# Weighted values of a row in one burst over two banks, a fourth bank for the first experts, loads on two queues, two tail items moved, and a new order of work

### Which function is being tuned?

```python
x = x + attn(moe(x, cond), W_qkv, ...)                 # banded scores without softmax, then layer norm
# cond2: 16 heads of 64, one shared key/value head, a null key and value in front
q = l2norm(xn @ Wq) * q_scale ; k = l2norm(k) * k_scale
sim = einsum('bhid,bjd->bhij', q, k) * 8 + attn_bias   # causal mask, row mask
attn = softmax(sim)
out = einsum('bhij,bjd->bhid', attn, v)                # the weighted values
z = ln(out @ Wout, g_out)
# ffn
h = silu(x@w1) * (x@w2) ; h = gelu(h@h1) ; h = gelu(h@h2) ; x = x + h @ w3
```

### What was edited?

`PV` becomes four items of a row each in place of eight of half a row: an item waits for all four `PT` copies of the row and for both T banks, then issues its four matmuls in one burst; ScalarE still copies half a row at a time. For group 0 the stage A items take their banks from a ring F of four, the three of M and the second of T, in place of M's three. The loads of `wt`, `wgT` and `condT` go to ScalarE's queue and those of `wg` and `wu` to SyncE's, ScalarE runs one small activation while it waits for data, and the constant it needs is made first. The second half of the first half group's third layer and its fourth layer (`l3` items 2 and 3, `l4`) move from the end of the last pass into the drain; `l3p` and `l4p` there are the same functions. All orders are new. Of the orders, TensorE's are shown here; those of the other engines differ in the same manner, with no item added or removed beyond these.

```diff
--- before.py
+++ after.py
@@ -52,131 +52,130 @@
     "pe start": """
-        rw.0 sim.0 exp.0 sim.1 exp.1 sim.2 exp.2-3 PT.0 sim.3 PT.1 exp.4 PV.0 sim.4 PT.2 down.0 sim.5 PT.3 qkv.0
-        scores.0 PV.1 mix.0 PT.4 sim.6 PT.5-6 sim.7 PV.2 z.0-1 PT.7 sim.8 z.2 sim.9 PT.8-9 xnT.0 PV.3 PT.10
-        sim.10 q.0-1 sim.11 kv.0 q.2 PT.11 q.3 PT.12 PV.4 qs.0-2 q.4-5 z.3 q.6 qs.3 PT.13 z.4 qs.4-5 PV.5-6 q.7
-        PT.14 kT.0 PT.15 qs.6 z.5 qs.7 PV.7 qst.0 z.6-7
+        sim.0 rw.0 sim.1 exp.0 sim.2 exp.1 sim.3 exp.2-3 PT.0-1 exp.4 PT.2 sim.4 down.0 sim.5 PT.3 qkv.0 PV.0
+        scores.0 PT.4-5 sim.6 mix.0 PT.6 sim.7 z.0-1 sim.8 PT.7 PV.1 PT.8 z.2-3 sim.9 PT.9 xnT.0 PT.10 sim.10
+        q.0 PT.11 q.1-2 sim.11 PV.2 kv.0 PT.12-13 q.3-4 z.4 qs.0-3 z.5 q.5-6 PT.14 q.7 PT.15 qs.4-7 PV.3 kT.0
+        qst.0 z.6-7
     """,
     "pe steady": """
-        sim.0 rw.0 exp.0-1 sim.1 exp.2-3 sim.2 exp.4 down.0 PT.0 sim.3 zT.0 PT.1 qkv.0 l1.0 sim.4 l1.1 PT.2 l1.2
-        PT.3 PV.0-1 l1.3 sim.5 scores.0 z.0 l2.0-1 PT.4 sim.6 l2.2 PT.5-6 l2.3 mix.0 sim.7 l3.0-1 PT.7 l3.2
-        sim.8 PV.2-3 sim.9 z.1 PT.8 xnT.0 l3.3 PT.9 kv.0 q.0 PT.10 sim.10 q.1 z.2-3 q.2 PT.11 sim.11 PV.4-5
-        qs.0-1 q.3 PT.12 q.4 z.4 q.5 PT.13 l4.0 q.6 PV.6 PT.14 qs.2-4 q.7 kT.0 PT.15 z.5 qs.5-7 PV.7 qst.0 z.6-7
+        rw.0 sim.0 exp.0-1 sim.1 exp.2-3 sim.2 exp.4 down.0 PT.0 zT.0 sim.3 qkv.0 PT.1 l1.0 PT.2 l1.1 PT.3
+        l1.2-3 sim.4 PV.0 sim.5 l2.0 scores.0 PT.4 l2.1-2 sim.6 PT.5 l2.3 mix.0 PT.6 sim.7 z.0 PT.7 l3.0 sim.8
+        PV.1 sim.9 z.1-2 PT.8 l3.1-2 PT.9-10 xnT.0 l3.3 kv.0 q.0 PT.11 q.1 sim.10 PV.2 sim.11 q.2 z.3 q.3 l4.0
+        q.4 qs.0-3 z.4 q.5 PT.12-13 q.6 kT.0 z.5 PT.14 q.7 PT.15 qs.4-7 PV.3 qst.0 z.6-7
     """,
     "pe seventh": """
-        rw.0 sim.0 exp.0-1 sim.1 exp.2-3 sim.2 exp.4 down.0 sim.3 zT.0 PT.0-1 qkv.0 PT.2 l1.0-1 PT.3 l1.2-3
-        sim.4 PV.0 scores.0 sim.5 PV.1 l2.0 sim.6 PT.4-5 z.0 PT.6 mix.0 sim.7 PV.2 l2.1 sim.8 l2.2 PT.7 z.1 l2.3
-        sim.9 PV.3 PT.8 xnT.0 l3.0 PT.9-10 kv.0 sim.10 l3.1 q.0 PT.11 q.1 sim.11 z.2 q.2 PV.4 q.3-4 z.3 qs.0-2
-        PT.12 q.5 PV.5 z.4 q.6-7 PT.13 qs.3-4 PT.14 qs.5 kT.0 z.5 PT.15 qs.6-7 PV.6 qst.0 PV.7 z.6-7
+        rw.0 exp.0 sim.0 exp.1-3 sim.1 exp.4 down.0 sim.2 PT.0 zT.0 PT.1 qkv.0 sim.3 l1.0-1 PT.2 l1.2-3 sim.4
+        scores.0 PT.3 sim.5 l2.0 PV.0 sim.6 mix.0 PT.4-5 z.0 PT.6 z.1 sim.7 l2.1 PT.7 sim.8 l2.2 PV.1 l2.3 PT.8
+        sim.9 z.2 PT.9 z.3 xnT.0 PT.10 l3.0 sim.10 kv.0 q.0 PT.11 q.1-2 sim.11 PV.2 qs.0-1 q.3 z.4 l3.1 PT.12
+        q.4-6 qs.2-4 PT.13-14 q.7 PT.15 z.5 qs.5-7 PV.3 qst.0 kT.0 z.6-7
     """,
     "pe last": """
-        sim.0 l3p.2 sim.1 l3p.3 sim.2 l4p.0 PT.0 zT.0 sim.3 PT.1 l1.0-1 sim.4 PT.2 l1.2-3 PV.0 sim.5 PT.3 l2.0-1
-        PT.4 l2.2 sim.6 PT.5 z.0 l2.3 sim.7 PV.1 PT.6 l3.0-1 PT.7 PV.2-3 z.1 sim.8 l3.2 z.2 sim.9 z.3 PT.8-9
-        l3.3 PT.10 sim.10 l4.0 PT.11 PV.4 sim.11 zTd.0 PV.5 z.4 l1d.0-1 PT.12 l1d.2-3 PT.13 z.5 l2d.0 PV.6 PT.14
-        l2d.1-3 z.6 l3d.0-1 PT.15 l3d.2-3 PV.7 l4d.0 z.7
+        sim.0 l3p.2 sim.1 l3p.3 sim.2 l4p.0 sim.3 PT.0 zT.0 PT.1 l1.0-1 sim.4 PT.2-3 l1.2-3 PV.0 sim.5 z.0
+        l2.0-1 sim.6 PT.4-5 z.1 l2.2-3 PT.6-7 l3.0 sim.7 PV.1 sim.8 z.2 l3.1 PT.8 l3.2 sim.9 PT.9-10 l3.3 z.3
+        sim.10 l4.0 PT.11 sim.11 zTd.0 PV.2 l1d.0 z.4 l1d.1 PT.12 l1d.2-3 PT.13 z.5 l2d.0-1 PT.14 l2d.2 PT.15
+        l2d.3 PV.3 z.6-7 l3d.0-1
     """,
     "pe drain": """
-        zT.0 l1.0-3 l2.0-3 l3.0-3 l4.0
+        l3p.2 zT.0 l3p.3 l1.0 l4p.0 l1.1-3 l2.0-3 l3.0-3 l4.0
     """,
...
     """,
     "sp last": """
-        l4p.0 l4.0 l4d.0
+        l4p.0 l4.0
     """,
     "sp drain": """
-        l4.0
+        l4p.0 l4.0
     """,
 }
 
@@ -217,16 +216,20 @@
 
 
 USES = {"rw": "M", "exp": "MMM", "down": "M", "qkv": "MMM", "scores": "M", "mix": "M", "xnT": "M",
-        "kv": "M", "q": "M", "ssq": "", "kT": "M", "sim": "SS", "PT": "T", "PV": "T", "zT": "M",
+        "kv": "M", "q": "M", "ssq": "", "kT": "M", "sim": "SS", "PT": "T", "PV": "TT", "zT": "M",
         "l1": "MM", "l2": "M", "l3": "M", "l4": "M"}
 BANKS = {"M": 3, "S": 2, "T": 2}
-
-
-def uses(step, k):
+RINGS = {ring: [(ring, i) for i in range(n)] for ring, n in BANKS.items()}
+RINGS["F"] = RINGS["M"] + [("T", 1)]
+
+
+def uses(step, g, k):
+
     step = PART.get(step, step)
     if step == "qs":
         return "S" if k == 0 else ""
-    return "MM" if (step, k) == ("exp", NX - 1) else USES.get(step, "")
+    rings = "MM" if (step, k) == ("exp", NX - 1) else USES.get(step, "")
+    return rings.replace("M", "F") if g == 0 and STAGE[step] == "A" else rings
 
 
 PHASES = {-1: "fill", 0: "start", NG - 2: "seventh", NG - 1: "last", NG: "drain"}
@@ -247,10 +250,10 @@
 
 def bank_plan():
 
-    last, turn, plan = {}, {r: 0 for r in BANKS}, {}
+    last, turn, plan = {}, {r: 0 for r in RINGS}, {}
     for step, g, k in passes("pe"):
-        for n, ring in enumerate(uses(step, k)):
-            bank = (ring, turn[ring] % BANKS[ring])
+        for n, ring in enumerate(uses(step, g, k)):
+            bank = RINGS[ring][turn[ring] % len(RINGS[ring])]
             turn[ring] += 1
             plan[step, g, k, n] = bank, last.get(bank)
             last[bank] = step, g, k, n
@@ -333,7 +336,7 @@
         bs = sb("bs", [128, 3, GB, 6])
         mv = sb("mv", [128, 3, GB, 2])
         ve = sb("ve", [128, 3, GB])
-        idle = sb("idle", [128, 1])
+        idle, idle_act = sb("idle", [128, 1]), sb("idle_act", [128, 1])
         rstd = sb("rstd", [128, 3, GB])
 
         qs = sb("qs", [128, NP, GT])
@@ -387,7 +390,7 @@
         load = {n: sem("ld_" + n) for n in a if n not in ("x", "mask")}
         mask_loaded = Signal("mask_loaded", 16)
         s_toep, s_toepl = sem("toep_stored"), sem("bias_loaded")
-        const = sem("const")
+        const, first_const = sem("const"), sem("first_const")
         pa, pd, pp, pg = sem("pro_act"), sem("pro_dve"), sem("pro_pe"), sem("pro_pool")
         null_sum, null_rstd = sem("null_sum"), sem("null_rstd")
         cg_ready, logits, routed, route_exp = sem("cg_ready"), sem("logits"), sem("routed"), sem("route_exp")
@@ -450,7 +453,7 @@
         DRAINED |= {("q", c, 0): (q_copied, c + 1) for c in range(NP)}
         DRAINED |= {("sim", n // 2, n % 2): (biased, n + 1) for n in range(GB * NB * 2)}
         DRAINED |= {("PT", n, 0): (pt_copied, n + 1) for n in range(4 * GB)}
-        DRAINED |= {("PV", n, 0): (ot_copied, n + 1) for n in range(2 * GB)}
+        DRAINED |= {("PV", n // 2, n % 2): (ot_copied, n + 1) for n in range(2 * GB)}
         for o in range(NO):
             DRAINED |= {("l1", o, 0): (silued, o + 1), ("l1", o, 1): (l1_gated, o + 1),
                         ("l2", o, 0): (l2_gelu, o + 1), ("l3", o, 0): (l3_ready, o + 1)}
@@ -483,9 +486,8 @@
                 sp.dma_start(dst, a[name] if src is None else src).then_inc(load[name], 16)
 
             sp.dma_start(xg[:], a["xT"][:, 0:GT]).then_inc(x_loaded.sem, 16)
-            fetch("wt", wt[:])
-            fetch("wgT", wgT[:])
-            fetch("condT", condT[:])
+            fetch("wg", wgu_raw[:, 0])
+            fetch("wu", wgu_raw[:, 1])
             fetch("cols", cols[:])
             fetch("rows", rows[:], bass.AP(tensor=a["rows"].tensor, offset=0, ap=[[0, 128], [1, NROW]]))
             fetch("wd", wd[:])
@@ -543,11 +545,11 @@
         @block.gpsimd
         def _(pool):
 
+            pool.memset(eps[:], LN_EPS).then_inc(first_const, 1)
             pool.memset(ident[:], 0.0)
             pool.memset(band[:], 1.0 / 64.0)
             pool.memset(sel_raw, 0.0)
             pool.memset(ones[:], 1.0)
-            pool.memset(eps[:], LN_EPS)
             pool.memset(mhalf[:], -0.5)
             pool.memset(prev, -BIG)
             pool.memset(flip, 0.0)
@@ -639,8 +641,11 @@
 
         @block.scalar
         def _(act):
-            act.dma_start(wgu_raw[:, 0], a["wg"]).then_inc(load["wg"], 16)
-            act.dma_start(wgu_raw[:, 1], a["wu"]).then_inc(load["wu"], 16)
+            act.dma_start(condT[:], a["condT"]).then_inc(load["condT"], 16)
+            act.dma_start(wgT[:], a["wgT"]).then_inc(load["wgT"], 16)
+            act.dma_start(wt[:], a["wt"]).then_inc(load["wt"], 16)
+            act.wait_ge(first_const, 1)
+            act.activation(idle_act[:], eps[:, 0:1], ACT.Copy)
 
             def experts_high(g, k):
                 act.wait_ge(load["wg"], 16)
@@ -739,7 +744,7 @@
                 pairs = slice(n % 2 * 4, n % 2 * 4 + 4)
                 act.wait_ge(pv_psum.sem, pv_psum.at(g, n + 1))
                 act.wait_ge(z_psum.sem, z_psum.at(g, n - 1))
-                act.activation(oT[:, pairs].rearrange("p c s -> p (c s)"), bank(g, "PV", n)[:],
+                act.activation(oT[:, pairs].rearrange("p c s -> p (c s)"), bank(g, "PV", n // 2, n % 2)[:],
                                ACT.Identity, bias=nval).then_inc(ot_copied.sem, 1)
 
             def zT_copy(g, k):
@@ -1044,7 +1049,8 @@
```

(47 more changed lines are left out.)

65 lines of the change are left out of this document (36 added, 29 removed).

### What does the profiler show before the change?

One profiled execution on the slowest core, in us unless ns is written; L12 is line 12 of the kernel. 1 busy time (PEld: TensorE's weight loads), 2 busy tenths in 40 slices (PEclk: granted clock), 3 DMA queues, 4 the chain that ended last, 5 costly groups with the idle time before them and its releaser, 6 DMA issues. The chain is left out here.

```text
span 851.9 us, 16700 instructions
## 1 busy us (share of the span) xinstructions
PE 800.9 (94%) x5368; PEld 599.7 (70%) x5368; DVE 589.0 (69%) x1581; ACT 603.0 (71%) x1649; POOL 447.4 (53%) x388
## 2 busy tenths in 40 slices
...
DMA packets 15588, 16.98 MB, mean 20 GB/s; under 512 B 1408, under 2 KB 13072, under 8 KB 15120
## 3 DMA queue, kind: packets, MB, share of 16 engines
...
q10 hardware_dynamic: 288, 0.66, 0.2%
...
## 5 line engine op out<-in xcount | busy, mean ns | idle before, releaser
L632 POOL TENSOR_TENSOR sb_sm<-sb_sm,sb_rden 128x512 f32<-128x512 f32 x128 | 135.9, 1068 | 209.0 <-DVE sb_rden L1097 209.0
L728 ACT ACTIVATE sb_sm<-sb_sm,sb_nmx 128x129 f32<-128x129 f32 x512 | 199.2, 393 | 26.7 <-DVE sb_nmx L1092 26.4
L1084 DVE SCALAR_TENSOR_TENSOR sb_sm<-ps_S,sb_rq,sb_biasm 128x129 f32<-128x129 f32 x512 | 140.9, 343 | 60.2 <-PE ps_S L1316 21.2
L625 POOL TENSOR_TENSOR sb_biasm<-sb_bias,sb_maskn 128x512 f32<-128x512 f32 x128 | 165.8, 1310 | 21.5 <-DVE sb_sm L1084 12.8
L615 POOL TENSOR_TENSOR sb_rq<-sb_qss,sb_mhalf 128x16 f32<-128x16 f32 x32 | 92.5, 2916 | 41.5 <-DVE sb_qss L1069 41.5
L728 ACT ACTIVATION_READ_ACCUMULATOR sb_sm<-sb_sm,sb_nmx 128x1 f32 x512 | 97.1, 190 | 0.0
L1316 PEld LDWEIGHTS ps_S<-sb_k,sb_qs 64*128 64x128 f32 x1024 | 64.8, 187 | 34.7 <-issue 32.9
L1316 PE MATMUL ps_S<-sb_k,sb_qs 64*128 64x129 f32 x1024 | 83.1, 291 | 6.5 <-DVE sb_sm L1084 6.5
L1092 DVE TENSOR_REDUCE sb_nmx<-sb_sm 128x4 f32<-128x516 f32 x128 | 85.8, 675 | 0.6
L735 ACT ACTIVATE sb_pT<-ps_T 128x512 f32<-128x512 f32 x128 | 75.0, 591 | 14.3 <-PE ps_T L1324 14.3
L1324 PE MATMUL ps_T<-sb_ident,sb_sm 128*128 128x128 f32 x512 | 76.8, 276 | 3.4 <-ACT sb_pT L735 2.4
...
## 6 DMA issues: line engine op xcount, KB each, us to landing
...
```

Of the source, the lines that this page charges most:

```text
L625: pool.tensor_tensor(biasm[:, heads, 1:NK], bias0[:, heads], maskn[:, j // 4].unsqueeze(1).broadcast_to([128, 4, S]), ALU.add)\
L632: pool.tensor_tensor(sm[:, heads, 1:NK], sm[:, heads, 1:NK], rden[:, heads].unsqueeze(2).broadcast_to([128, 4, S]), ALU.mult)\
L728: ins = act.activation(sm[:, h], sm[:, h], ACT.Exp, bias=nmx[:, h:h + 1], accum_out=den[:, h:h + 1])
L1084: ins = dve.scalar_tensor_tensor(sm[:, h], bank(g, "sim", n, odd)[:, m * NK:(m + 1) * NK], rq[:, k * HEADS + h:k * HEADS + h + 1], biasm[: ...
```

### How fast was the old version?

| | before |
|---|---|
| time, median of 3 | 853.04 us |
| profiled execution, its time | 853.67 us |
| its span in the trace | 851.9 us |
| TensorE busy | 800.9 us, 94% |
| ScalarE busy | 603.0 us, 71% |
| VectorE busy | 589.0 us, 69% |
| GpSimd busy | 447.4 us, 53% |
| TensorE busy, 0 to 60 us | 45.4 us |
| TensorE busy, 60 to 155 us | 81.7 us |
| TensorE busy, 155 to 655 us | 491.5 us |
| TensorE busy, 800 to 852 us | 42.7 us |

### What was predicted before the run?

The prediction took TensorE, busy 94% of the span, to bound the kernel. Gains of 15 us from joins, fewer kind changes and covered waits, less about 4 us of new waits, gave 842 us, range 835 to 849 us.

### Faster or slower?

The kernel now needs 3.1% less time.

The changed kernel takes 826.59 us (median of 4, 824.95 to 828.18) against 853.09 us for the kernel before (median of 4): 26.5 us less, ratio 0.9689 with a 95% interval of 0.9669 to 0.9710.

What follows compares the result with a forecast made beforehand.

Steps and rivals of the forecast that it cites:

- What bounds the kernel: Whole kernel: TensorE bounds it, busy 94% of the span, so a gain is a shorter matmul stream or a vanished wait.
- Fifteen joins of half rows for 2.3 us: PV bursts: 15 new joins of two half rows, each saving 0.15 us, about 2.3 us together.
- four fewer changes of kind a steady pass for 3 us: Steady order: about four fewer changes of item kind, each priced like a join; with the other passes an estimated 3 us.
- The wait of the normed input's transposes, 5 us back: xnT waits 11.1 us in eight passes for VectorE; extra PT and z between mix and xnT give 5 us back.
- Start pass and load phase, 2 us together: Of sim's 6.5 us of waits, mostly in the start pass, and the load phase, 2 us together come back.
- The tail, 3 us: Tail: moved third-layer items cover 3.8 us of waiting for the last layer norm, 3 us back.
- New waits for 4 us: PV bursts: both T banks taken at once, next PT waits for copies of 0.68 us each; about 4 us lost.
- the strongest case against: Hand-over shows at each of 32 bursts, 0.7 us each, 22 us, ending at 860 us; chance of slower 0.04.

### Why was the prediction right in direction and wrong in size?

The kernel became 26.5 us faster (853.1 to 826.6 us) where 11 us were forecast. The main cause is the new orders of the five engines, taken together; some 21 us are left for them when the other parts, undone one at a time, are taken off, if the parts add up. Between the two traces TensorE waits 14.6 us less, makes 58 fewer changes of the array's shape (5.4 us at 93 ns each, read from the steps between matmuls) and spends 9.6 us less at half clock (up to 4.8 us). The other parts are small. With the weighted values again as half rows, issued side by side in the same places, the kernel took 825.6 us, the same or less. Without the fourth bank and the new load queues it took 829.3 us, 2.7 more. With the two tail items back, and VectorE's queue kept free, it took 829.0 us, 2.4 more. With only the order of the start pass as before, half rows included, it took 834.9 us, 8.3 more.

- **What bounds the kernel: right.** TensorE was said to bound it, so that a gain is a shorter stream or a vanished wait. It is busy 96% of the span after, and idle time (14.6 us), clock (up to 4.8) and shape changes (5.4) add up to 24.8 of the 27.1 us by which the traces differ.

- **Fifteen joins of half rows for 2.3 us, four fewer changes of kind a steady pass for 3 us: right in sum, partly by luck.** 58 changes of shape at 93 ns are 5.4 us, and 15 fewer runs of `PV`, whose first pair of matmuls is 51 ns slower, 0.8 us. Fifteen is right as the net count of such runs, 47 to 32, though in the old start pass the two neighbours belong to different rows. What counts is the change of the array's shape, not of the item: from transposes to split-precision matmuls, both of full shape, the step is 28 ns in place of 109, and the first of those takes 0.31 us in place of 0.23, which cancels.

- **The wait of the normed input's transposes, 5 us back: right in net size, with half of the reason.** In the five steady passes that wait fell from 7.8 us to nothing while 3.8 us of small waits came, and they took 473.3 us in place of 480.2; together with 28 fewer shape changes (2.6 us) the 4.0 us less of idle time give 6.6 of these 6.9 us. In the seventh pass idle time fell by another 1.5 us. The prediction put it down to work that TensorE's own order sets between `mix` (the weighted values of the banded attention) and these transposes, `xnT`. Such work covers the wait, but that alone does not save time: with TensorE's `xnT` behind one ready item and the other orders left alone, the kernel took 874.2 us, 21 more. The wait for the norm was gone and came back as 1.45 and 2.10 us behind ScalarE, which had the older order, and the clock fell behind those.

- **Start pass and load phase, 2 us together: the step that failed.** The start pass went from 78.2 to 68.5 us. The prediction took only the waits that `sim` shows in the list and allowed a third of them. But in the start pass TensorE was idle for 10.8 of the 78.2 us behind VectorE, ScalarE and GpSimd, had a stretch of 3.4 us at half clock and 45 changes of shape (32 after, 1.2 us). With its old orders alone it took 75.7 us again. 4.5 us of idle time, up to 1.7 us of clock and 1.2 us of shape make 7.4 of the 9.7 us. The load phase and the rest of the fill pass gave 0.6 us: bank and loads carry 2 to 3 us there, but without them the new fill pass takes 79.4 us, more than the 77.9 us of before.

- **The tail, 3 us: too small, and on a wrong ground.** It gave 8.1 us, and only 2 to 3 us of it is the move of two items that the prediction counted. On the old orders that move gave 1.3 us, because the last row's softmax ended at 815.5 us, 0.7 us before its transposes started, and `PV` and `z` stand behind them. The new last pass brings these transposes to 84.8 us after its start, from 93.3 us, and leaves third-layer work to stand behind the last `z`, so that TensorE never stops there. Before, it was busy for 0.66 us of the 4 us ahead of the first layer and went on at half clock for 3.4 us.

- **The clock: not in the sum at all.** The page of before shows slices under full clock, and the stretches at half clock add up to 13.9 us (4.3 after). Those of the start pass and of the tail followed waits, so these waits were worth more than themselves. In the run with `xnT` one item later, half clock made some 11 of the 21 us.

- **New waits for 4 us, and the strongest case against (0.7 us at each of 32 bursts): wrong.** In the start pass a `PT` waited 0.2 us once for a burst's copy, and a burst 0.8 us once for a `PT` copy; half rows side by side, without the double wait, saved 1.0 us, within the spread of the runs. The new orders have other work between a burst and the next `PT`. The danger was real, but in the orders: half rows apart, the first one earlier, took 861.0 us, and the second one later 844.3 us, of which 41 more shape changes and 30 more runs of `PV` explain 5.3 us.

By term: start and fill pass gave 8.3 us more than forecast, the tail 5.1, and the 4 us of new waits did not come; joins, changes of kind and the wait for the norm, 10.3 us forecast, stand against 8.7 us in the steady and seventh passes, where most of them lie. That is the way from the 11 us forecast to the 27.1 us between the traces, within 0.3 us.

What stays open: the gain of the steady passes (6.9 us) was not undone by a run of its own; that it is theirs is shown by its return, 473.3 to 473.6 us, in five more kernels with these steady orders, and by 480.2 us with the old ones in two. The orders of the seventh and the last pass were not undone by themselves either. One more difference was in every variant of the changed kernel and not tried alone: in the first group VectorE waits for the low part of `wqkv` before it prepares the mask. How much of the clock's effect would remain without any gain in waits was not tried.
